# An embedding tower with pairwise products: one GpSimd wait per gathered field, fewer ring waits on VectorE, and all lookups ahead of the first product quad

**Profiler page.** How to read it: one execution, slowest core, us unless ns; L and a number is a source line. 1 busy time by engine, 2 the same in 40 slices (tenths; PEclk the granted TensorE clock), 3 DMA queues, 4 the chain that set the end, 5 groups by cost and what they waited for, 6 DMA issues and landing times.

```text
span 180.0 us, 3413 instructions
## 1 busy us (share of the span) xinstructions
PE 175.5 (97%) x1425; PEld 60.6 (34%) x1425; DVE 140.5 (78%) x140; ACT 44.8 (25%) x69; POOL 106.6 (59%) x115
## 2 busy tenths in 40 slices
PE   6999999989999999999999999999999999999994
PEld 1344443322222222223222232222322222237882
DVE  6999998949989869859885998858987688973400
ACT  4958880040002011140112200122012120003523
POOL 6777777776777757756787888778882130000000
PEclk9999999999999999999999999999999999999999
DMA  5999992010000000010000000000000000000000
GB/s 166 260 247 381 411 365 52 11 18 13 16 11 19 14 11 15 14 16 7 15 11 15 10 9 15 12 10 18 9 11 0 4 0 0 0 0 0 4 0 0
DMA packets 6799, 9.86 MB, mean 55 GB/s; under 512 B 1976, under 2 KB 4604, under 8 KB 6784
## 3 DMA queue, kind: packets, MB, share of 16 engines
q1 hardware_dynamic: 3696, 8.00, 13.9%
q0 software_dynamic: 2944, 1.51, 4.6%
q10 hardware_dynamic: 144, 0.13, 0.3%
HBM read 9.63 MB, written 0.00 MB: 54 GB/s over the span
## 4 chain that ended last, share of the span: by engine, by line
PE 96%; DMA 1%; ACT 1%; issue 0%
PE ps L665 35%; PE ps L679 26%; PE ps L630 9%; PE ps L691 8%; PE ps L625 5%; PE ps L706 4%; PE ps L716 4%; PE ps L641 2%; DMA hot_ids_sb<-hot_ids 1%; PE ps L610 1%; PE ps L595 1%; PE ps L725 1%; ACT eT L496 0%; ACT ids L470 0%; ACT eT L497 0%
## 5 line engine op out<-in xcount | busy, mean ns | idle before, releaser
L572 DVE TENSOR_TENSOR prod<-ps,eT 128x1024 f32<-128x1024 f32 (+2 forms) x91 | 110.0, 1265 | 21.8 <-PE ps L665 19.2
L460 POOL DMA_INDIRECT gathered<-tbl,ids_sb x92 | 89.1, 968 | 31.0 <-issue 23.1
L665 PE MATMUL ps<-eT,w_sb 32*128 32x512 f32 (+2 forms) x380 | 68.5, 640 | 0.0
L679 PE MATMUL ps<-prod,sel 128*32 128x512 f32 x380 | 50.5, 604 | 0.0
L665 PEld LDWEIGHTS ps<-eT,w_sb 32*128 32x128 f32 (+2 forms) x380 | 21.6, 183 | 45.5 <-issue 30.6
L557 DVE TENSOR_SCALAR hot<-ids_half,row_of 125x2048 bf16<-125x2048 f16 x34 | 23.3, 753 | 0.7 <-ACT ids_half L479 0.6
L630 PE MATMUL ps<-hot,lower 125*32 125x512 bf16 x272 | 21.6, 396 | 0.0
L447 POOL TENSOR_TENSOR tabs<-tabs 128x512 f32<-128x512 f32 x12 | 15.4, 1287 | 10.1 <-ACT tabs L521 9.9
L679 PEld LDWEIGHTS ps<-prod,sel 128*32 128x32 f32 x380 | 8.0, 108 | 32.3 <-issue 20.0
L521 ACT ACTIVATE tabs<-ps 128x512 f32<-128x512 f32 x12 | 7.2, 597 | 40.1 <-PE ps L691 40.1
L691 PE MATMUL ps<-z_sb,w_sb 128*32 128x512 f32 x128 | 16.7, 595 | 0.0
(11 more groups left out here) (34 smaller groups left out, 49.6 us busy)
## 6 DMA issues: line engine op xcount, KB each, us to landing
w_sb<-w SPq DMA_DIRECT2D x1, 1536.0 KB, 17.6
gathered<-tbl,ids_sb POOLq DMA_INDIRECT x92, 2.3
tabs<-hot SPq DMA_DIRECT2D x3, 448.0 KB
w_sb<-wst SPq DMA_DIRECT2D x1, 640.0 KB
w_sb<-wst SPq DMA_DIRECT2D x1, 576.0 KB, 13.0
tabs<-hot SPq DMA_DIRECT2D x1, 560.0 KB
w_sb<-wst SPq DMA_DIRECT2D x1, 512.0 KB, 12.0
w_sb<-w SPq DMA_DIRECT2D x1, 512.0 KB, 17.9
```

Of the source, the lines that this page charges most:

```text
L460: pool.indirect_dma_start(gathered[J][:, b, K * r:K * r + K], None, tables[f], bass.IndirectOffsetOnAxis(ap=ids_sb[:, F * b + f:F * b + f ...
L572: dve.tensor_tensor(prod[:, x:x + n, :], ps[:, s:s + n, :], eT[:, I:I + 1, :].broadcast_to([P, n, B]), ALU.mult).then_inc(multiplied, 1)
L665: mm = pe.matmul(ps[:, RUN_BANK[p] + i - first, :], w_sb[rows, w_tile(q), :], eT[rows, J, :], start=True, stop=True)
L679: mm = pe.matmul(z_ps[K * (u % G):K * (u % G) + K, :], sel[:, u // G, :], prod[:, RUN_SLOT[p] + t - FIRST_TILE[p], :], start=(u < G), stop ...
```

**Starting point.**

| what | value |
|---|---|
| time, median of 3 (lowest to highest) | 181.72 us (180.49 to 181.96) |
| the profiled execution: its time, its span | 181.79 us, 180.0 us |
| TensorE busy | 175.5 us, 97% of the span |
| VectorE busy | 140.5 us, 78% |
| GpSimd busy | 106.6 us, 59% |
| ScalarE busy | 44.8 us, 25% |
| granted TensorE clock | 1.00 in every stretch |

**Reference program.**

```python
e = jnp.stack([tbl_f[ids[:, f]] for f in range(39)], axis=1)      # 512 x 39 x 32
p = e[:, ROW, :]; q = e[:, COL, :]                                # 741 pairs
z = jnp.einsum('bpc,apc,bpa->bp', p, w, q)                        # 512 x 741
h = jnp.concatenate([z, dense_ctx], axis=1)                       # 512 x 757
h = jnp.maximum(h @ W_top1 + b_top1, 0.0)                         # 512
h = jnp.maximum(h @ W_top2 + b_top2, 0.0)                         # 256
y = h @ W_top3
```

**Change tried.** Three edits. The first plan steps: all ten lookups of block 4 now stand ahead of quad 0, and the first sums (of the two tiles of quad 0) follow quad 2 and the turn of block 3, instead of sums of eight tiles after quad 4. GpSimd waits once ahead of the four gathers of a field, instead of ahead of each gather, and its first four gathers go without a wait instead of the first three. VectorE waits for a place in the ring only where the sums that free it stand behind the quad in the plan; elsewhere TensorE has done them ahead of the products that VectorE waits for anyway.

```diff
-FIRST_GATHERS = 3
@@ plan()
               ("hot", 2, 0, 8), ("look", 2, 0, 8), ("lower", 3), ("keep", 2), ("hot", 3, 0, 6),
-              ("look", 3, 0, 2), ("quad", 0), ("hot", 3, 6, 8), ("look", 3, 2, 4), ("quad", 1), ("hot", 3, 8, 10),
-              ("look", 3, 4, 6), ("quad", 2), ("look", 3, 6, 8), ("quad", 3), ("look", 3, 8, 10), ("keep", 4),
-              ("quad", 4), ("keep", 3)]
-    sums(2, True)
-    for q in range(5, NQUAD):
+              ("look", 3, 0, 6), ("hot", 3, 6, 10), ("look", 3, 6, 10), ("quad", 0), ("quad", 1),
+              ("quad", 2), ("keep", 4), ("keep", 3)]
+    sums(0, True)
+    for q in range(3, NQUAD):
@@
+_t_at = [next(i for i, s in enumerate(PLAN) if s[:2] == ("quad", q)) for q in range(NQUAD)]
+_sums_at = [i for i, s in enumerate(PLAN) if s[0] == "sums"]
+SLOT_WAITS = [run_ahead(p, RUN_SLOT) and SUMS_THROUGH[run_ahead(p, RUN_SLOT) - 1] for p in range(NRUN)]
+SLOT_WAITS = [n if n and _sums_at[n - 1] > _t_at[RUNS[p][0]] else 0 for p, n in enumerate(SLOT_WAITS)]
@@ paced()
-    n = NCHUNK * sum(FIELDS_IN[J] for J in GATHERED) - FIRST_GATHERS
+    n = sum(FIELDS_IN[J] for J in GATHERED) - 1
     return [at[(len(at) - SPARE) * g // n] for g in range(n)]
@@ gpsimd
-            for g, (J, r, b) in enumerate((J, r, b) for J, r in fields for b in range(NCHUNK)):
+            for g, (J, r) in enumerate(fields):
                 f = BLOCKS[J][r]
-                if g >= FIRST_GATHERS:
-                    hots, runs = PACED[g - FIRST_GATHERS]
+                if g > 0:
+                    hots, runs = PACED[g - 1]
                     add(runs)
                     if runs == 0:
                         pool.wait_ge(hot_made, hots)
                     else:
                         pool.wait_ge(multiplied, runs)
-                pool.indirect_dma_start(
-                    gathered[J][:, b, K * r:K * r + K], None, tables[f],
-                    bass.IndirectOffsetOnAxis(ap=ids_sb[:, F * b + f:F * b + f + 1], axis=0),
-                ).then_inc(rows_in[J], 16)
+                for b in range(NCHUNK):
+                    pool.indirect_dma_start(
+                        gathered[J][:, b, K * r:K * r + K], None, tables[f],
+                        bass.IndirectOffsetOnAxis(ap=ids_sb[:, F * b + f:F * b + f + 1], axis=0),
+                    ).then_inc(rows_in[J], 16)
@@ vector
-                        if run_ahead(p, RUN_SLOT):
-                            dve.wait_ge(summed, SUMS_THROUGH[run_ahead(p, RUN_SLOT) - 1])
+                        if SLOT_WAITS[p]:
+                            dve.wait_ge(summed, SLOT_WAITS[p])
```

**Forecast.** TensorE was taken to bound the kernel where the change acts. New order (-0.5 to +0.6 us), ring waits (-0.5 to -1 us) and GpSimd (at most 0.4 us gained) were summed to about -0.5 us: 181.2 us, range 179.6 to 182.9.

**After the run.** About level: a run takes 0.39% more time than it did.

| | before | after |
|---|---|---|
| median of 29 executions | 181.28 us | 181.54 us |
| lowest to highest | 180.36 to 182.23 us | 181.15 to 183.16 us |
| ratio after/before, 95% interval | | 1.0039 [1.0020, 1.0059] |
| profiled execution: time, span | 181.79, 180.0 us | 181.12, 179.4 us |
| TensorE / VectorE busy | 175.5 / 140.5 us | 174.4 / 140.0 us |

A forecast was written before the change was run, and what follows sets the result against it.

The forecast's parts named there:

- within 1%: Whole kernel: time after the change within 1% of before, chance 0.58.
- both orders finish the ninth multiply near 43.4 us. From there the traces should run alike: VectorE at the start: freed from a 2.31 us wait for a ring place, it works through and makes up its later start.
- the extra sum step: TensorE at the start: summing the first two tiles alone and the next two alone adds about 1.07 us.
- the vanished wait: TensorE ahead of the transposes at 38.06 us: its 0.46 us wait for copies of looked-up block 4 goes away.
- The balance of -0.5 to +0.6 us: New order of the first plan steps: its net effect on the time, between -0.5 and +0.6 us.
- The term for the ring waits: VectorE's covered ring waits: at most some 0.03 us per multiply, only where TensorE waits for VectorE; -0.5 to -1 us.
- GpSimd's term: GpSimd's gathers: one wait per field makes the margin behind the last gather safer, worth at most 0.4 us.
- forecast 31.8: TensorE at the start: with all lookups first, the last lookup ends near 31.8 us instead of about 36.5.
- forecast 33: VectorE at the start: its first multiply starts near 33 us instead of 27.74.
- The slower case named in the prediction: Start: VectorE, idle until the first product, doesn't make it up; TensorE keeps the extra sum step, waits for banks: 183.8 us.

**Why the prediction was wrong.**

Forecast was a gain of 0.5 us, likeliest "within 1%"; measured was a loss of 0.4% (0.7 us over 29 executions of each). The time, 181.54 us, lies in the range of 179.6 to 182.9, but the direction was wrong. That the measured time is also near the forecast of 181.2 us is luck: the forecast was reckoned from 181.72 us for the kernel before, which over 29 executions took 181.28. The sum was loose too: near nothing for the new order, -0.5 to -1.0 us for the ring waits and up to -0.4 us for GpSimd add up to about -0.7 to -0.9 us by their middles, and no reason was given for -0.5.

**Main cause, shown.** The new order sums the first four tiles of products in two half steps (two tiles each) with other products between them. Each half step holds TensorE for 0.98 us, as long as a whole one. The sums of tiles 0 to 7 rose from 1.86 to 2.96 us on the engine that sets the end; with savings and new waits netted, the stretch from the first lookup of block 4 (the last of the looked-up blocks, where the two orders part) to the products of quad 5 (where they meet again) went from 15.33 to 16.18 us, and that loss stayed to the end: from that lookup to the last copy of ScalarE it was 0.86 us more. With the new order alone it was 0.84 us more; with the new waits alone, 0.02 us less. Half steps set apart in the otherwise unchanged old order cost 0.82 us; set side by side they cost nothing (0.02 us less). In the new kernel, summing the first four tiles in one whole step gave back 0.55 of the 0.85 us.

**The step that failed first: "both orders finish the ninth multiply near 43.4 us. From there the traces should run alike".** The idea was that VectorE, freed from a wait of 2.31 us for a place in the ring, catches up, and that what TensorE gained or lost ahead of that point no longer counts. The prediction had the extra sum step at 1.07 us (measured 1.10) and the vanished wait at 0.46 us, and then let VectorE's steady work swallow most of the difference. Counted from the first lookup of block 4, the ninth multiply ended at 18.16 us before and 18.60 us after, so even that was 0.44 us late. And VectorE was not the engine to ask: behind the ninth multiply it waited for products in both kernels, 0.39 us before and 0.81 us after. An engine that next waits for TensorE can't absorb TensorE's extra work. The balance of -0.5 to +0.6 us should have been centred at +0.6 (1.07 less 0.46), not near zero. Two further terms were not in it: TensorE's waits for banks, 0.73 us more, and the cheaper lookups, 0.48 us less; with them the stretch comes to the measured +0.85.

**The term for the ring waits, -0.5 to -1.0 us, measured nothing.** Out of 85 waits for a place in the ring 76 went, each guessed at up to 0.03 us. Seven multiplies in a row took 8.16 us with the waits and 8.16 us with six of the seven gone, and the product pair at 133 us kept its 1.52 us. With the waits alone changed (74 gone) the kernel took 1.0012 of the time before, 0.9986 at the least. No row of the profile had supported the 0.03 us: it was an allowance, and together with the first step it turned the sign.

**GpSimd's term, at most 0.4 us, measured nothing.** One wait per field cut its waits behind VectorE from 7.2 to 4.0 us (2.1 with the waits alone), but the last block's transposes moved only with everything else (135.05 to 134.36 us, like quad 5), and no wait stands ahead of them in either trace. The rows had been there in time.

**What held.** Lookups in a row are cheaper, 6.59 us for ten instead of 7.07 in five pairs, a gain that the prediction did not have; they end 6.59 us behind their start, which in the time of the trace before is 31.74 us (forecast 31.8). Part of that hit is luck: the four product quads that stood ahead of the last lookups hold TensorE for 4.25 us, so that without the cheaper lookups it would have been 32.2. VectorE's first multiply came at 32.92 us in that time (forecast 33). The wait of 0.46 us ahead of block 3's transposes went.

**The slower case named in the prediction** (VectorE idle behind the lookups, TensorE keeps the extra step and waits for banks) is what happened, in direction and mechanism, but at 0.7 to 0.9 us and not the 2.1 us that 183.8 is above the 181.72 us of before. VectorE idled 2.67 us ahead of its first multiply. Its part is the smaller one, 0.73 us of waits for banks against 1.10 us of sums, but it also limits what mending the sums can win: with the half steps made whole, its nine multiplies in a row (10.27 us) held the products of quad 3 to 1.68 us, and the products of quads 0 to 4 took 0.63 us more than in the old order, of which the cheaper lookups took back 0.48.

**Left open.** With the new order alone the timed ratio (1.0089, from 1.0051 on) is somewhat above what its trace explains (0.46%). The new order with its two half steps side by side was not run.

**What to carry to other kernels.**

When a step list is reordered, look at where groups are cut: a step that fills half of the array's column groups costs as much as a full one once other work stands on both sides of it, and nothing extra next to its other half. Extra work on the busiest engine is absorbed only where that engine next waits; look there, not at the engine that waits for it. And a wait that is already satisfied when it is reached gets no credit unless two rows of the profile show a gap that goes with it.

**What the runs showed of the hardware.**

- A sum step of two tiles (four matmuls) took 0.98 us with products on both sides, and added nothing when its other half followed: three steps (2, 2 and 4 tiles) in 1.85 us against 1.86 us for two of 4 tiles.
- Going back and forth between lookups (125*32 in the rows) and products (32*128 and 64*128) had a price: 0.48 us for four more breaks in ten lookups, about 0.12 us each.
- GpSimd leaves 0.30 us between two gathers whether there is a wait between them or not.
- The start is uneven by up to 2.8 us (first lookup of block 4 from 23.61 to 26.41 us). In the slowest of these, the new kernel with its first four tiles summed in one step, a table came late (ScalarE waited 1.17 us for it, until 6.91 us), TensorE stood idle for 2.08 us, and from 9 to 11 us the granted clock was 0.50, the lower level of 1.2 GHz. That run's stages (us; busy of PE, PEld, DVE, ACT, POOL; PEclk; DMA share; GB/s):

```profile
7.00:8.00 1.00, 0.00 (x0) 0.00 (x0) 1.00 (x2) 1.00 (x3) 0.69 (x2) 1.00 1.00 267
8.00:9.00 1.00, 0.84 (x12) 0.41 (x16) 1.00 (x3) 1.00 (x3) 0.98 (x1) 0.61 1.14 221
9.00:10.00 1.00, 1.00 (x16) 0.53 (x12) 1.00 (x2) 1.00 (x2) 0.72 (x1) 0.50 1.13 277
```

  In the trace of the kernel before, the first matmuls of the lookups took about the same long times (0.62 and 0.64 us for four, against 0.61 and 0.68 there) while the column of the granted clock reads 1.00, so there the durations tell more than the column.
